# Building the counts and edge sums of a graph layer from windows of 5 nodes and one tile of 128 edges

## The diff under test

The count build takes the targets in 625 windows of 5 nodes, each with one tile of 128 edges. The codes of an edge (source lane, key, target) go to a table of their own in the first stage; GpSimd gathers each window's 128 edges by 5 indirect DMAs (one window per partition), subtracts the window's base, TensorE transposes them and ScalarE puts them as fp16 in tiles16. One VectorE operation makes the source one-hots of 16 tiles, another the key one-hots (125 keys) of 16 tiles; both are stored with two tiles interleaved, so the innermost run is two elements. TensorE makes one product of 125 columns for each window, four windows in a bank, and ScalarE copies 500 columns at a time. The weighted attributes stay fp32: they are gathered and transposed 128 windows at a time, multiplied with fp32 target one-hots 32 tiles at a time, masked by VectorE so that each tile keeps its own rows, summed by one more matmul, and split and written by GpSimd. x and its layer-norm sums move ahead to the first stage. The loops over windows are written out. The slow general path now runs if a window of 5 nodes has more than 128 edges.

```diff
-    WIN = 18
+    WIN = 5
     NW = -(-N // WIN)
+    KEYS = WIN * BLOCKS
+    CAP = P
+    WGROUPS = -(-NW // P)
+    LASTW = NW - (WGROUPS - 1) * P
+    NT = WGROUPS * P
+    QUAD = 4
+    NQ = -(-NW // QUAD)
+    BT = 16
+    NB = -(-NW // BT)
...
+        edge_code = nc.dram_tensor("edge_code", [EP, CW], f32).ap()
+        edge_weight = nc.dram_tensor("edge_weight", [EP, K_ATTR], f32).ap()
...
+                for g in range(WGROUPS):
+                    nc.gpsimd.indirect_dma_start(code_rows[:, g].rearrange("p e w -> p (e w)"), None, edge_code,
+                                                 bass.IndirectOffsetOnAxis(win_start[:, g:g + 1], 0)
+                                                 ).then_inc(s_code_rows[g], 16)
+                pool.wait_ge(s_masks, 3)
+                for g in range(WGROUPS):
+                    pool.wait_ge(s_code_rows[g], 16)
+                    for n in range(2):
+                        last = nc.gpsimd.tensor_scalar(code_rows[:, g, :, 1 + n], code_rows[:, g, :, 1 + n],
+                                                       win_base[:, n * WGROUPS + g:n * WGROUPS + g + 1], None, ALU.subtract)
+                    last.then_inc(s_rel, 1)
...
+                x_in(sp, x_tiles, s_x)
...
+                sp.dma_start(edge_code.rearrange("(p e) w -> p e w", e=EPP), code_tile).then_inc(s_code_out, 16)
...
+                    sp.dma_start(edge_weight.rearrange("(p e) w -> p e w", e=EPP)[:, some, :], attr[:, some, :]
+                                 ).then_inc(s_weight_out, 16)
...
+                link(nc.vector.tensor_copy(code_tile[:, :, 2], dst_i))
+                nc.vector.scalar_tensor_tensor(code_tile[:, :, 1], code_tile[:, :, 2], float(BLOCKS), src_block, ALU.mult,
+                                               ALU.add).then_inc(s_code, 1)
...
+                act.wait_ge(s_x, 32)
+                act.wait_ge(s_ln_cleared, 1)
+                for i in range(BLOCKS):
+                    n = nodes_of(i)
+                    if i >= 2:
+                        act.wait_ge(s_ln_step, i - 1)
+                    nc.scalar.activation(banks[6 + i % 2][0:n, 0:D], x_tiles[0:n, i], ACT.Copy,
+                                         accum_out=ln_sum[0:n, i:i + 1]).then_inc(s_ln_step, 1)
...
+                    act.wait_ge(s_code_t, g + 1)
+                    nc.scalar.copy(tiles16[:, :, g * P:(g + 1) * P],
+                                   banks[g % 4][:, 0:CW * P].rearrange("p (w n) -> p w n", w=CW)).then_inc(s_tiles, 1)
...
+                for g in range(WGROUPS):
+                    pe.wait_ge(s_rel, g + 1)
+                    if g >= 4:
+                        pe.wait_ge(s_tiles, g - 3)
+                    for n in range(CW):
+                        last = nc.tensor.transpose(banks[g % 4][:, n * P:(n + 1) * P], code_rows[:, g, :, n], ident[:, :])
+                    last.then_inc(s_code_t, 1)
...
+                    def weight_rows_in(g):
+                        if g >= 2:
+                            pool.wait_ge(s_weight_t, g - 1)
+                        if g >= 3:
+                            pool.wait_ge(s_rows, 2 * (g - 2))
+                        nc.gpsimd.indirect_dma_start(weight_rows[:, g % 2].rearrange("p e k -> p (e k)"), None, edge_weight,
+                                                     bass.IndirectOffsetOnAxis(win_start[:, g:g + 1], 0)
+                                                     ).then_inc(s_weight_rows[g], 16)
+                    def sums_of(h):
+                        n = min(HGN, N - h * HGN)
+                        pool.wait_ge(s_sums_out, h + 1)
+                        nc.gpsimd.tensor_scalar(sums16[EWR, 0:n], sums32[EWR, 0:n], 1.0 / DSCALE, None, ALU.mult).then_inc(s_split, 1)
+                        pool.wait_ge(s_split, 3 * h + 1)
+                        nc.gpsimd.tensor_scalar(high16[EWR, 0:n], sums16[EWR, 0:n], high_sign[EWR, :], None, ALU.mult).then_inc(s_split, 1)
+                        nc.gpsimd.tensor_scalar(sums32[EWR, 0:n], sums32[EWR, 0:n], sum_scale[EWR, :], None, ALU.mult).then_inc(s_split, 1)
+                        pool.wait_ge(s_split, 3 * h + 3)
+                        pool.wait_ge(s_taken, min((h + 1) * HGN // (QUAD * WIN), NQ))
+                        nc.gpsimd.tensor_tensor(counts3[EWR, BLOCKS - 1, h * HGN:h * HGN + n], sums32[EWR, 0:n],
+                                                high16[EWR, 0:n], ALU.add).then_inc(s_rows, 1)
+                    for g in range(2):
+                        weight_rows_in(g)
+                    pool.wait_ge(s_pad_counts, 1)
+                    pool.wait_ge(s_weight_rows[1], 16)
+                    for h in range(HG):
+                        if h % 2 == 0 and h // 2 + 2 < WGROUPS:
+                            weight_rows_in(h // 2 + 2)
+                            pool.wait_ge(s_weight_rows[h // 2 + 2], 16)
+                        sums_of(h)
...
+                    def onehots(b):
+                        pairs = -(-tiles_in(b) // 2)
+                        if b >= 2:
+                            dve.wait_ge(s_quads, BQUADS * (b - 1))
+                        for made, all_of, which, size in ((pair_src, lane_pairs, 0, P), (pair_key, key_pairs, 1, KEYS)):
+                            own = tiles16[:, which, b * BT:b * BT + 2 * pairs].rearrange("p (n s) -> p n s", s=2)
+                            last = nc.vector.tensor_tensor(
+                                made[:, b % 2, 0:pairs],
+                                all_of[:, :].rearrange("p (v s) -> p v s", s=2).unsqueeze(1).broadcast_to([P, pairs, size, 2]),
+                                own.unsqueeze(2).broadcast_to([P, pairs, size, 2]), ALU.is_equal)
+                        last.then_inc(s_onehots, 1)
+                    def dst_onehots(g):
+                        if g > 0:
+                            dve.wait_ge(s_sum_mm, 2 * g)
+                        nc.vector.tensor_tensor(oh_dst.rearrange("p (n d) -> p n d", d=WIN),
+                                                tiles16[:, 2, g * P:(g + 1) * P].unsqueeze(2).broadcast_to([P, P, WIN]),
+                                                node_of[:, :].unsqueeze(1).broadcast_to([P, P, WIN]), ALU.is_equal
+                                                ).then_inc(s_oh_dst, 1)
+                    def mask(h):
+                        dve.wait_ge(s_sum_mm, h + 1)
+                        if h > 0:
+                            dve.wait_ge(s_sum_rows, h)
+                        nc.vector.tensor_tensor(masked.rearrange("p (m c) -> p m c", m=2),
+                                                banks[4 + h % 2][:, 0:HGN].rearrange("p (m c) -> p m c", m=2),
+                                                own_tiles[:, :].unsqueeze(1).broadcast_to([P, 2, SCOLS]), ALU.mult
+                                                ).then_inc(s_masked, 1)
+                    for b in range(NB):
+                        onehots(b)
+                        if b % 8 == 1:
+                            dst_onehots(b // 8)
+                        if b % 4 == 1 and b > 4:
+                            mask((b - 5) // 4)
+                    mask(HG - 1)
...
+                    def products(b):
+                        pe.wait_ge(s_onehots, b + 1)
+                        for q in quads_in(b):
+                            if q >= 4:
+                                pe.wait_ge(s_taken, q - 3)
+                            for m in range(quad_windows(q)):
+                                j = q * QUAD + m - b * BT
+                                last = nc.tensor.matmul(banks[q % 4][:, m * KEYS:(m + 1) * KEYS], pair_src[:, b % 2, j // 2, :, j % 2],
+                                                        pair_key[:, b % 2, j // 2, :, j % 2], start=True, stop=True)
+                            last.then_inc(s_quads, 1)
...
+                    def edge_sums(h):
+                        g = h // 2
+                        pe.wait_ge(s_oh_dst, g + 1)
+                        pe.wait_ge(s_weights_of, g + 1)
+                        if h >= 2:
+                            pe.wait_ge(s_masked, h - 1)
+                        for m in range(2):
+                            G = h % 2 * 2 + m
+                            last = nc.tensor.matmul(banks[4 + h % 2][:, m * SCOLS:(m + 1) * SCOLS], weights_of[:, G * P:(G + 1) * P],
+                                                    oh_dst[:, G * SCOLS:(G + 1) * SCOLS], start=True, stop=True)
+                        last.then_inc(s_sum_mm, 1)
+                    def sum_rows(h):
+                        pe.wait_ge(s_masked, h + 1)
+                        if h > 0:
+                            pe.wait_ge(s_sums_out, h)
+                        nc.tensor.matmul(banks[7][EWR, 0:HGN], attr_rows[:, :], masked, start=True, stop=True).then_inc(s_sum_rows, 1)
+                    for b in range(NB):
+                        products(b)
+                        if b % 8 == 2:
+                            weights_across(b // 8)
```

(122 more changed lines are left out.)

331 lines of the change are left out of this document (120 added, 211 removed).

## The computation

```python
h = relu(layernorm(x))                       # 3125 x 256
deg = segment_sum(1, dst); dinv = where(deg > 0, deg ** -0.5, 0)
norm = dinv[src] * dinv[dst]                 # one per edge
for l in range(5):
    edge_fea = concat([attr[:, 3:] @ ew1[l], attr[:, 0:3] @ ew2[l]], -1)
    agg = segment_sum(norm[:, None] * (h[src] + edge_fea), dst)
    h = relu(concat([h, agg], 1) @ mlp_w[l] + mlp_b[l])
    h = batchnorm over the nodes (bn_g, bn_b), then relu except in the last layer
out = x + h
```

## Baseline

| what | value |
|---|---|
| median of three runs | 1289.02 us |
| span of the profiled execution | 1289.1 us |
| PE busy, matmuls | 1153.4 us, 89% |
| DVE (VectorE) busy | 598.3 us, 46% |
| ACT (ScalarE) busy | 318.5 us, 25% |
| POOL (GpSimd) busy | 101.8 us, 8% |
| DVE / PE / ACT / POOL busy from 200 to 240 us | 39.24 / 33.48 / 29.40 / 13.77 of 40 us |
| last DVE instruction of the first stage, end | 148.2 us |
| first DVE work of the count build | 158.6 us |
| last GpSimd work of the count build | 378.8 to 379.2 us |

### One profiled run, no edit

How to read it: one execution, slowest core, us unless ns; L and a number is a source line. 1 busy time by engine, 2 the same in 40 slices (tenths; PEclk the granted TensorE clock), 3 DMA queues, 4 the chain that set the end, 5 groups by cost and what they waited for, 6 DMA issues and landing times.

```text
span 1289.1 us, 22443 instructions
## 1 busy us (share of the span) xinstructions
PE 1153.4 (89%) x7626; PEld 641.0 (50%) x7626; DVE 598.3 (46%) x1360; ACT 318.5 (25%) x688; POOL 101.8 (8%) x151
## 2 busy tenths in 40 slices
PE   4968488888879999979999989999799998999995
PEld 4958444444445544446444455444464444644444
DVE  6669589999975211155211273111551113721115
ACT  0000057777765200023000141000230001410001
POOL 3001233333310000000000000000000000000000
PEclk9999999999888999989999989999899999999997
DMA  7490141111120000000000000000000000000006
GB/s 283 194 2 32 47 115 13 14 14 13 13 22 25 9 8 13 11 10 17 16 8 8 9 8 24 8 16 8 9 16 16 8 8 17 0 8 15 9 8 200
DMA packets 61432, 41.27 MB, mean 32 GB/s; under 512 B 43333, under 2 KB 55649, under 8 KB 60512
## 3 DMA queue, kind: packets, MB, share of 16 engines
q1 hardware_dynamic: 61408, 40.99, 13.0%
HBM read 35.28 MB, written 5.70 MB: 32 GB/s over the span
## 4 chain that ended last, share of the span: by engine, by line
PE 64%; DVE 3%; DMA 1%; ACT 1%; issue 1%; DVEq 0%
PE bank L1281 42%; PE bank L1268 8%; PE bank L1250 7%; PE bank L1293 6%; DMA work<-dst_factor_dram 1%; DVE countsT L1141 1%; DVE work L1074 0%; DVE work L1034 0%; PE bank L1231 0%; ACT hs L1155 0%; ACT hT L1162 0%; DVE hT L1133 0%; DVE stats L1084 0%; DVE small L1114 0%; ACT hT L1191 0%
## 5 line engine op out<-in xcount | busy, mean ns | idle before, releaser
L1281 PE MATMUL bank<-countsT,hs 128*128 (+1 forms) x3000 | 559.1, 348 | 0.0
L1281 PEld LDWEIGHTS bank<-countsT,hs 128*128 128x128 f16 x3000 | 259.5, 98 | 295.0
L1074 DVE TENSOR_TENSOR work<-bank,work 128x512 f32<-128x512 f32 (+1 forms) x70 | 43.6, 623 | 465.8 <-PE bank L1281 448.8
L1191 ACT ACTIVATE hT<-work,small 128x512 f32 (+2 forms) x70 | 46.8, 668 | 609.2 <-DVE work L1079 609.2
L747 PE MATMUL bank<-work,hT 128*128 128x450 f16 x522 | 149.9, 399 | 51.9 <-DVE work L699 45.9
L699 DVE TENSOR_SCALAR work<-iota_row,work 128x450 f16<-128x450 f16 x522 | 166.2, 391 | 5.0 <-PE bank L756 3.7
L1250 PE MATMUL bank<-work,hT 128*128 128x256 f16 (+1 forms) x750 | 108.8, 287 | 27.8 <-DVE hT L1044 27.8
L1268 PE MATMUL bank<-countsT,hs 128*128 128x512 f16 x500 | 127.6, 381 | 0.0
L1250 PEld LDWEIGHTS bank<-work,hT 128*128 128x128 f16 (+1 forms) x750 | 75.9, 103 | 67.8 <-DVE hT L1044 31.2
L833 ACT CAST countsT<-bank 128x450 f32 (+1 forms) x174 | 90.8, 536 | 54.0 <-PE bank L756 49.5
L747 PEld LDWEIGHTS bank<-work,hT 128*128 128x128 f16 x522 | 60.4, 149 | 72.9 <-issue 24.9
(11 more groups left out here) (160 smaller groups left out, 654.9 us busy)
## 6 DMA issues: line engine op xcount, KB each, us to landing
countsT<-src_lane_dram SPq DMA_DIRECT2D x7, 1920.0 KB, 19.6
work<-dst_factor_dram SPq DMA_DIRECT2D x30, 256.0 KB, 3.1
hs<-in_x SPq DMA_DIRECT2D x1, 3072.0 KB
work<-edge_table SPq DMA_DIRECT2D x174, 16.5 KB, 1.7
work<-in_L_gnn_mlp_w SPq DMA_DIRECT2D x5, 512.0 KB, 4.0
countsT<-in_x SPq DMA_DIRECT2D x4, 640.0 KB, 6.6
out<-countsT SPq DMA_DIRECT2D x4, 640.0 KB
edge_table<-countsT SPq DMA_DIRECT2D x7, 330.0 KB, 2.2
```

The costliest lines, as they stand in the source:

```text
L1191: nc.scalar.activation(hT3[:, h, bass.ds(c * CH, width(c))], summed[:, h, 0:width(c)], ACT.Relu, bias=bias_now[:, h:h + 1]).then_inc(s_rel ...
L1281: last = nc.tensor.matmul(banks[h][:, 0:w], hs4[:, i, s, h * P:(h + 1) * P], countsT[:, bass.ds(c * CH + i * NP, w)], start=(i == 0 and s ...
```

## On the chip

The edit saved 8.5% of the run time.

The changed kernel takes 1178.42 us (median of four runs, 1177.37 to 1180.84) against 1288.18 us for the kernel before (median of four, 1287.15 to 1290.88). The ratio is 0.9146, 95% interval 0.9130 to 0.9162, so it is faster by 8.5%, 110 us. The prediction of 1184 us was 5.6 us too high.

A forecast was written before the change was run, and what follows sets the result against it. VectorE's one-hots were taken to bound the old count build. The build was to shorten by 112 us and the first stage to gain 5: 1289 - 112 + 5, about 1182 us; predicted 1184 us, range 1165 to 1218 us.

The forecast's parts named there:

- 93 us of one-hots: New count build, VectorE: source and key one-hots at 2.4 us per batch, 39 batches, make 93 us.
- 9 of other VectorE work: New count build, VectorE: target one-hots and masks, estimated at 9 us, bringing VectorE to 102 us.
- 8 for two engines that hold each other up: New count build: VectorE and ScalarE, both near 102 us, hand buffers to each other, adding some 8 us.
- 5 at the end: End of the new count build: the last chain from mask to GpSimd adds 5 us.
- 4 at the start: Start of the new count build: the wait for fetched edges, about 10 us, goes; 4 us of block start stay.
- Each batch of 16 windows costs VectorE 1.21 + 1.18 us: Count build: operations of 2048 and 2000 elements at the source one-hots' rate, 1358 ns for 2304, take 2.4 us.
- The rival: VectorE in the build: two-element runs slow 39 batches to 345 us, kernel about 1420 us; chance of any slowdown over 0.3%: 0.04.
- the forecast's own sum: Whole kernel: 1289 us, less 112 for the build, plus 5 for the first stage, about 1182 us.
- ScalarE's copies, 0.59 us each: Count build, ScalarE: 157 copies of 500 columns at 0.59 us, 93 us, plus some 8 us of small copies.
- TensorE needs 74 to 90 us for its products: Count build, TensorE: 625 products at 119 ns each take 74 us, perhaps 90 with wider operands.
- The first stage gets 5 us longer: First stage: gains transposes and checks on 625 windows, loses the split of attributes; 5 us added.
- bound by VectorE alone: Old count build: VectorE's one-hots, 166.2 + 39.4 us with almost no waits, bound it; nothing else starts until done.

## Looking back

### Why the prediction was right, and where it missed

The forecast was 1184 us; 1178.4 us was measured, against 1288.2 us for the kernel before. The main cause is the one that the forecast named: VectorE sets the pace of the count build, and the change halves its work there. With windows of 5 nodes in one tile instead of 18 nodes in three, a tile needs 125 key columns instead of 450, and the one-hot elements per partition fall from 522 x 450 + 29 x 2304 = 302 thousand to 39 x 4048 + 506 = 158 thousand. The count build, from the last VectorE operation of the first stage to the first of the next block, was 231.5 us long, of which VectorE worked 211.2 us; now it is 121.2 us, of which it works 104.7 us (its operations counted from start to start, without its waits). So 106 us of the 110 us are work that VectorE no longer does, and 4 us are idle time. That VectorE still sets the pace was tested: with the key one-hots made twice the kernel took 1230.4 us (one run), and the build was 47.8 us longer, of which the added operations themselves are 44.4 us. Relieving VectorE alone would not have been enough, though: see the end of this section.

The forecast added up, for the new build, 93 us of one-hots, 9 of other VectorE work, 8 for two engines that hold each other up, 5 at the end and 4 at the start, 119 us. Along VectorE the trace has 95.1, 9.7, 8.2, 6.9 and 1.5 us, 121.2 us in all. These terms fit better than the reasons given for them. Point by point:

- *Each batch of 16 windows costs VectorE 1.21 + 1.18 us, although the innermost run is two elements.* Right as lengths: undisturbed the two operations last 1.22 and 1.19 us. The Trainium skill ("VectorE: DVE Perf Modes", section "The perf-mode tier table (the rule you actually need)") gives 1224 ns for a 16-bit tensor_tensor of 2048 elements; this trace agrees with its 1.22 us, so interleaving two tiles kept the fast rate. But undisturbed they start 1.14 and 1.11 us after one another, so all one-hots need 88.0 us (measured with GpSimd's split left out) and not 93. In the changed kernel GpSimd stretches them by 7.0 us. That the sum of lengths came within 2 us of the measured 95.1 us is luck.
- *The rival: two-element runs fall back to 1092 ns for 500 elements, and the kernel takes 1420 us.* It did not occur: 2048 elements take 1.22 us. (With its 345 us in place of 93 the forecast's own sum would be 1434 us.)
- *ScalarE's copies, 0.59 us each, make it as long as VectorE, about 101 us against 102.* Mis-sized. The duration was right (0.60 us) but four copies in a row take 2.01 us, one every 0.50 us; its build work is 78.6 us of copies and 9.8 us of small ones, and it waits some 20 us for products and 10.5 us for GpSimd.
- *TensorE needs 74 to 90 us for its products.* Too high: the 625 products are 51.7 us busy, and in full activity 16 of them take 1.12 us.
- *Two balanced engines cost each other 8 us.* The size was close and the reason wrong: the engines are not balanced, and the loss comes from GpSimd, for which the forecast has no term here. With GpSimd's split of the attribute sums left out the kernel took 1156.9 us, 21.5 us less; with the same operations kept on scratch data, waited for by nobody, it took 1176.6 us. In the changed kernel the first two lasted 7.54 and 7.11 us and held up ScalarE, TensorE and then VectorE for 6.2 us; later many of VectorE's one-hots lengthened to between 1.4 and 1.8 us. Waits and stretching together are 15.2 of the 20.5 us by which the build is longer than without the split.
- *The last chain, from mask to GpSimd, costs 5 us.* Right in kind: VectorE is idle for 6.9 us there, 1.5 us with the split left out. GpSimd's last operations run undisturbed, at about 1 us each, and this part is mostly their length.
- *4 us at the start of the build instead of 10.* Right in kind: VectorE's idle time there went from 10.39 to 1.47 us. It used to wait for the first fetched edges, and its inputs are now in SBUF.
- *The first stage gets 5 us longer.* This step failed: it became 2.1 us shorter. VectorE waited 12.7 us before its lookup multiplications instead of 16.2, of which 3.5 instead of 8.2 us were for TensorE's products. No run tests what shortened it. It ended between 144.5 and 147.5 us in four kernels with the new first stage and between 148.2 and 149.5 us in five with the old one, one execution each: the size of the gain is uncertain, but a lengthening by 5 us did not occur in any. The layer-norm sums show no cost there: it ended at 146.1 us with them and at 146.3 us with them moved back to the build.

The miss of 5.6 us is thus mostly the first stage, 7 us below its forecast, against a build 2 us above it; the forecast of 1184 us also stood 2 us above its own sum of 1182.

The forecast also read the kernel before as bound by VectorE alone. It was, but only just. With two thirds of its key one-hots left out the kernel before took 1271.4 us, with two thirds of all tiles left out of VectorE's keys and TensorE's products 1264.1 us: 20 and 28 us less, not 110 (one run each). In the first of them VectorE had only some 120 us of work left in the build, about as little as in the changed kernel with its 105, and the build was still 210.7 us long, as TensorE was busy for 36.26 of 40 us. Behind TensorE came a ring of waits through ScalarE and GpSimd in every turn of 6 windows: in the kernel with a third of the tiles, leaving out 48 layer-norm operations outside that ring left the length of the build unchanged (203.0 and 203.1 us), while two ScalarE operations of 0.34 and 0.36 us fewer in each turn of it took another 31 us (1261.2 to 1230.3 us). So the change reached 110 us because, in the same rewrite, it relieved VectorE, cut TensorE's columns (522 products of 450 to 625 of 125) and replaced 29 turns of the ring by 10 steps of attribute sums. No run separates the last of these from the rest. The move of the layer-norm sums, which looks like a necessary part, was worth 2.5 us by itself, not clear of the uncertainty: with them back in the build the kernel took 1180.9 us.

### What to carry to other kernels

For one-hot products over sorted items, choose the window so that its items fit one tile: the key width shrinks with the window, and VectorE's and TensorE's work with it. Before crediting a change with the busiest engine's saving, ask what stands second and third, and follow the chain of one turn through the engines: here cutting VectorE's keys, or keys and products, to a third in the old arrangement gave 20 to 28 us of the 110. Add up an engine's work from start to start and not from durations, which overlap. Small operations on GpSimd are not free beside a VectorE that never pauses; moving ten steps of four operations off it would have been worth up to 21 us.

### What the runs showed of the hardware

- GpSimd can be kept out of its work by an uninterrupted stream of VectorE operations with two inputs in SBUF, for much longer than one of them lasts. One of GpSimd's operations on 8x320 elements took 0.78 to 1.09 us with VectorE idle, about 2.4 us when the two engines took turns, and 7.11 to 10.03 us (up to 12.19 us in the run with key one-hots made twice) when one-hots of 1.2 us followed one another without a gap. The Trainium skill ("SBUF — State Buffer", section "Who interferes with whom") says that a DVE instruction with two SBUF inputs contends with a GpSimd instruction that reads SBUF, and, of the modes that use two ports, that whoever issues first holds the shared pair for the whole instruction. The trace agrees that the two contend; the long waits, over six to ten VectorE operations, are more than one held instruction.
- When such a long operation ends is not random. All ten that lasted over 7 us, in three runs, ended 0.7 to 1.0 us, which is about their own undisturbed length, after one of two things: the start of a mask, VectorE's one operation with an input in PSUM (171.95 us in the changed kernel, whose first long operation ended at 172.92; with the operations on scratch data masks at 170.31, 179.68, 189.80 and 199.18 us and ends at 171.28, 180.72, 190.84 and 199.92), or the end of VectorE's stream (179.17 us in the changed kernel, end of the second at 180.12). So it looks as if a GpSimd operation that is held up waits rather than works slowly, and gets in only there. Why at other times it takes turns with the one-hots, at about 2.4 us for each of its operations, is open.
- The gather issued by GpSimd suffers as well: 5.10 us under the stream in the run with the split left out, 0.95 to 1.95 us in the first stage of the changed kernel. All seven gathers of the five kernels with the new build that lasted 3.65 us or more ended 0.9 us after the start of a mask. The first two gathers of the build, under the same stream, took only 1.93 and 1.86 us.
- A little idle time on the leading engine may pay for itself: with the layer-norm sums back in the build ScalarE was loaded to 39.79 of 40 us and VectorE paused for 9.2 us in all, but the long GpSimd operations and the wait of 6.2 us behind them were gone, and the kernel lost only 2.5 us. This is read from one pair of traces; no run tests it by itself.
